# Issuing a tile's projections ahead of the previous tile's transposes, in the first layer and in both attention layers

**Profile.** How to read it: one execution, slowest core, us unless ns; L and a number is a source line. 1 busy time by engine, 2 the same in 40 slices (tenths; PEclk the granted TensorE clock), 3 DMA queues, 4 the chain that set the end, 5 groups by cost and what they waited for, 6 DMA issues and landing times.

```text
span 4355.2 us, 35238 instructions; the slowest of 8 cores (4291.7 to 4355.2 us)
## 1 busy us (share of the span) xinstructions
PE 2854.4 (66%) x10797; PEld 1069.5 (25%) x10940; DVE 1468.3 (34%) x2161; ACT 561.7 (13%) x860; POOL 516.6 (12%) x933
## 2 busy tenths in 40 slices
PE   2655656344577878538989954448787763799980
PEld 1211212111222222203333321112222220343430
DVE  2673333343423232432122124342232332322216
ACT  0011111001121211021000100102112112111101
POOL 3000000100000000024233310000000002333320
PEclk9877767666555555759898876665555575899995
DMA  6100000200000000067556520000000006655542
GB/s 104 15 0 10 8 10 8 44 0 0 1 0 1 1 0 1 10 91 88 73 67 82 65 39 0 0 1 0 1 0 1 1 10 90 85 83 80 82 65 96
DMA packets 136867, 143.15 MB, mean 33 GB/s; under 512 B 33436, under 2 KB 115356, under 8 KB 136688
## 3 DMA queue, kind: packets, MB, share of 16 engines
q0 software_dynamic: 129632, 128.01, 20.9%
q1 hardware_dynamic: 7056, 12.88, 0.9%
HBM read 249.90 MB, written 12.58 MB: 60 GB/s over the span
## 4 chain that ended last, share of the span: by engine, by line
PE 58%; DVE 21%; issue 7%; DMA 6%; ACT 4%; POOL 3%; DVEq 1%; another core or an unknown queue 0%; ACTq 0%; SPq 0%; POOLq 0%
PE pA L1013 6%; PE pQKV L498 5%; PE pG L1018 5%; PE pP L277 5%; PE pX3a L1069 4%; PE pX3b L1069 4%; PE pAV L689 3%; DVE g2f L298 2%; DMA W1g<-w_i 2%; PE pST L706 1%; PE pST L709 1%; PE pS L706 1%; PE pS L709 1%; PE pWo L786 1%; PE pS L623 1%
## 5 line engine op out<-in xcount | busy, mean ns | idle before, releaser
L1013 PE MATMUL pA<-HN,W1a 128*128 128x512 bf16 (+1 forms) x1380 | 363.5, 408 | 84.4 <-DMA W1g<-w_i 46.9
L1018 PE MATMUL pG<-HN,W1g 128*128 128x512 bf16 (+1 forms) x1382 | 353.5, 399 | 1.7 <-issue 0.2
L1037 DVE SCALAR_TENSOR_TENSOR HG<-pA,b1ac,scr 128x512 bf16<-128x512 f32 (+1 forms) x176 | 132.1, 750 | 589.6 <-ACT scr L1032 589.6
L995 POOL DMA_DIRECT2D W1a<-w_i x384 | 238.1, 620 | 733.6 <-PE pG L1018 711.6
L751 DVE CAST Arbc<-pS 64x512 bf16<-64x512 f32 x32 | 21.8, 682 | 696.5 <-PE pS L746 696.5
L999 POOL DMA_DIRECT2D W1g<-w_i x384 | 241.3, 629 | 29.7 <-issue 29.6
L498 PE MATMUL pQKV<-AQ,XT 128*128 128x512 bf16 x748 | 235.9, 485 | 11.9 <-DVE rope L474 9.4
L564 PE MATMUL pT<-k_cI,f16c 128*128 128x128 f16 x128 | 18.7, 300 | 330.1 <-DVE f16c L557 330.1
L1032 ACT ACTIVATE scr<-pG,b1gc 128x512 bf16<-128x512 f32 (+1 forms) x176 | 120.9, 687 | 880.5 <-PE pG L1018 762.0
L769 POOL DMA_DIRECT2D AO<-wo_i x8 | 4.3, 557 | 1903.5 <-DVE AoT L754 1903.5
L1013 PEld LDWEIGHTS pA<-HN,W1a 128*128 128x128 bf16 (+1 forms) x1408 | 142.5, 103 | 277.1 <-issue 166.8
(11 more groups left out here) (240 smaller groups left out, 3640.1 us busy)
## 6 DMA issues: line engine op xcount, KB each, us to landing
W1a<-w_i POOLq DMA_DIRECT2D x320, 128.0 KB, 7.0
W1g<-w_i POOLq DMA_DIRECT2D x320, 128.0 KB, 7.4
W2i<-w_i POOLq DMA_DIRECT2D x42, 256.0 KB, 16.9
wst<-Wqkv POOLq DMA_DIRECT2D x24, 256.0 KB, 3.7
AQ<-wqkv_i POOLq DMA_DIRECT2D x16, 384.0 KB, 15.5
XS<-x POOLq DMA_DIRECT2D x16, 256.0 KB, 14.9
x1h<-XS SPq DMA_DIRECT2D x16, 256.0 KB, 2.0
out<-of_sb SPq DMA_DIRECT2D x8, 512.0 KB, 3.2
```

What stands on the lines that cost most here:

```text
L995: E("ge", lambda e, j=j, b5=b5, wa=wa, l=l, bb=bb: e.dma_start(out=W1a[bb][:, 512 * j:512 * j + wa], in_=self.dw1[l, 128 * j:128 * (j + 1) ...
L1013: ins = e.matmul(pA[pp][0:wh, :], W1a[bb][:, 512 * j + 128 * i5:512 * j + 128 * i5 + wh], HNc[:, 512 * j:512 * (j + 1)], start=(j == 0), s ...
L1018: ins = e.matmul(pG[pp][0:wh, :], W1g[bb][:, 512 * j + 128 * i5:512 * j + 128 * i5 + wh], HNc[:, 512 * j:512 * (j + 1)], start=(j == 0), s ...
L1037: E("ve", lambda e, wh=wh, pc=pcglob, pp=pp: e.scalar_tensor_tensor(HG[0:wh, 512 * pc:512 * (pc + 1)], pA[pp][0:wh, :], b1ac[0:wh, pc:pc + ...
```

**Starting point.**

| of the kernel before | value |
|---|---|
| time, median of 2 runs | 4402.95 us (4364.53 to 4441.38) |
| the profiled execution: time, span | 4356.89 us, 4355.2 us |
| TensorE / VectorE / ScalarE busy | 66% / 34% / 13% of the span |
| phase A's tile loop | about 312 to 800 us |
| projection stages of the attention layers | from 839 us, and up to 2906 us |
| 2100 to 2200 us (FFN) | 351 matmuls, granted clock 0.80 |
| 2200 to 2300 us (FFN) | 376 matmuls, granted clock 0.94 |
| 1200 to 1700 us (attention scores) | granted clock 0.50 |

**Reference program.**

```python
qkv = x @ W_qkv.T + b_qkv;  q, k, v = split(qkv)
g   = sigmoid(x @ W_gate.T + b_gate)
x1  = layernorm(x + q * cumsum(k * v, axis=sequence) * g)
y   = x1
for l in range(2):
    h = shift_token(y)                       # upper half of the features from the token before
    q, k, v = split(h @ wqkv[l])             # 8 heads of 64
    q, k = rotary(l2norm(q) * qs), rotary(l2norm(k) * ks)
    y = y + local_attention(q, k, v, window=512) @ wo[l]
    h = layernorm(shift_token(y)) * lg + lb
    a, gt = split(h @ w1[l] + b1)
    y = y + (a * gelu(gt)) @ w2[l] + b2
out = layernorm(x1 + y)
```

**Patch.** In phase A the transposes of tile t-1 move behind the prefix sum of tile t, and the copy of them into XT stands in VectorE's list between the product with q and the gating of tile t. So the projections of tile t precede them in TensorE's list, and V of tile t waits for the copy of tile t-2 instead of t-1. In the attention layers the projections of tile t+1 are put before the chain and the transposes of tile t, and wait for the rotation of tile t-1, the last reader of their buffer.

```diff
-            w = [("ve", ve_ext[t - 1])] if t > 0 else []
+            if t >= 2:
+                w = [("ve", ve_ext[t - 2])]
+            elif t == 1:
+                w = [("ve", ve_kv[0])]
+            else:
+                w = []
             E("pe", lambda e, t=t: qkv_group(e, t, pP3, [4, 5], bqkv_r, WqkvT, 3072),
               wait=w, inc=[("pe", 1)])
...
             ve_t1[t] = C["ve"]
+            if t > 0:
+                ve_ext[t - 1] = self.transpose_tile_to_xt(
+                    t - 1, pP3, [("ve", ve_x1[t - 1]), ("ve", ve_kv[t])])
...
-            ve_ext[t] = self.transpose_tile_to_xt(
-                t, pP3, [("ve", ve_x1[t]), ("ve", ve_kv[t])])
+        ve_ext[NT - 1] = self.transpose_tile_to_xt(
+            NT - 1, pP3, [("ve", ve_x1[NT - 1])])
...
-        for t in range(NT):
+        def emit_mm(t):
             pq = pQKV[t % 2]
             w = [dq_done, ("ve", ve_qs2), db_rope]
             if t > 1:
-                w.append(("ve", ve_qkT[t - 2]))
+                w.append(("ve", ve_roped_by_t[t - 2]))
...
+        emit_mm(0)
+        for t in range(NT):
+            if t + 1 < NT:
+                emit_mm(t + 1)
+            emit_chain(t)
+            emit_tr(t)
```

More of the change, by code:

```diff
@@ L486, in layer_att @@
         ve_qkT = {}
-        for t in range(NT):
+        ve_roped_by_t = {}
+        pe_qkv_by_t = {}
+        def emit_mm(t):
             pq = pQKV[t % 2]
-            pt4 = pT4[t % 2]
             w = [dq_done, ("ve", ve_qs2), db_rope]
             if t > 1:
-                w.append(("ve", ve_qkT[t - 2]))
+                w.append(("ve", ve_roped_by_t[t - 2]))
             def mmqkv(e, t=t, pq=pq):
@@ L503, in layer_att, with emit_chain @@
             E("pe", mmqkv, wait=w, inc=[("pe", 1)])
-            pe_qkv = C["pe"]
+            pe_qkv_by_t[t] = C["pe"]
+        def emit_chain(t):
+            pq = pQKV[t % 2]
+            pe_qkv = pe_qkv_by_t[t]
             E("ve", lambda e, t=t, pq=pq: e.tensor_copy(
@@ L558, in layer_att, with emit_tr @@
                     f16c[:, sl], f16c[:, sl], f16b[:, sl], op=OP.add))
-            ve_roped = C["ve"]
+            ve_roped_by_t[t] = C["ve"]
+        def emit_tr(t):
+            pt4 = pT4[t % 2]
             def trq(e, pt4=pt4):
@@ L567, in trq @@
                 return ins
-            w = [("ve", ve_roped)]
+            w = [("ve", ve_roped_by_t[t])]
             w.append(("ve", ve_qkT[t - 2]) if t > 1 else ("ve", ve_qs2))
```

**After the run.** Change in run time: -9.7%.

The changed kernel takes 3916.55 us (median of 11 runs, 3904.35 to 3988.34); the kernel before, run beside it, takes 4356.24 us (median of 10 runs). The ratio is 0.9027, 95% interval 0.8986 to 0.9068: 424 us less of 4356 (406 to 442 by the interval). It leaves out the runs in which one die had a lower granted clock and took longer, so it isn't quite that of the two medians (0.899).

What follows compares the result with a forecast made beforehand. Both stages were taken as bound by a serial loop, TensorE and VectorE idling in turn. Savings of 190 and 213 us, 403 less perhaps 20, took 4403 to about 4000, then 3985 us; range 3890 to 4090.

Steps and rivals of the forecast that it cites:

- VectorE's 7.1 us wait per tile: Attention layers: projections fit under the vector chain, so VectorE's wait goes, 15 times in each of two layers: 213 us.
- the loop's new length: Phase A's tile loop: taken as 18 us per tile, 12.7 us less, 15 times, is 190 us.
- a TensorE-bound loop of 20.0 us: Phase A: prefix sum 3.7 us, transposes 1.0 and projections 15.3 make the tile's loop 20.0 us.
- The way to the other side: Whole kernel: strongest way for the forecast to fail, ending at about 4345 us; within 2% 0.04, slower 0.02.
- a slow clock throughout phase A: Phase A, part of the failing case: all at the slow clock, saving only 25 us.
- a lower clock in the FFN stages: FFN stages, some 1100 us, in the failing case: 351 instead of 376 matmuls in 100 us, costing 75 us.
- new waits in the attention layers: Attention layers, in the failing case: half of their gain is lost to new waits.
- The prediction's three stages: Phase A and the two attention layers: 190 and 213 us less, in sum 403 us.
- the stages' edges: Edges of the changed stages: perhaps 20 us of the 403 us gain is lost there.
- Its last sum: Whole kernel: 403 us less perhaps 20 us at the edges, from 4403 to about 4000 us.
- the lower profiled time: Whole kernel before the change: its lower time in the profile argued for somewhat less than 4000, so 3985 us.

**Why the prediction was right.**

**The main cause.** Before, TensorE's list held each tile's transposes ahead of the next tile's projections. The transposes wait for the vector chain, and the vector chain of the next tile waits for the projections, so the two engines took turns. With the projections ahead, they work side by side: phase A's tile went from 30.67 to 17.10 us and the attention layers' tile from 20.36 to 13.40 us. On core 0 the three stages lose 192.5, 101.3 and 103.3 us, together 397 of the 410 us by which its span shrank. With phase A's part alone the kernel took 0.953 of its time before and with the attention part alone 0.954, about 203 and 198 us less of 4326.5. The Trainium skill, page Perfetto Trace Analysis, section Optimization Strategy, advises interleaving stretches whose most-contended engine differs; this case agrees, at the scale of single tiles (30.67 to 17.10 us).

**The attention layers: right, at the forecast size.** The prediction took VectorE's 7.1 us wait per tile away, 15 times in two layers: 213 us. Measured: 205 us on core 0, since 6.96 us per tile went. The projections do fit under the vector chain, with some 4 us to spare on TensorE, and no new wait came. That the projections also wait for an earlier reader of their buffer doesn't matter: with the old, later wait the stages took 215 to 217 us instead of 218 to 219, so there too the order made the gain.

**Phase A: right; the loop's new length a little too long.** The prediction put the projections straight behind the transposes, found a TensorE-bound loop of 20.0 us at the mixture of clocks seen before and about 17.5 with every matmul at the fast level (its own terms, 3.7 + 1.0 + 13, add up to 17.7), and took 18 for a clock that would mostly stay up. Measured: 17.10 us in the steady state, because all 54 projection matmuls run at the fast level of 2.4 GHz (8 in 1.90 us; granted clock 1.00 on all eight cores from 430 to 580 us). A few tiles at the start still ran slowly on five cores, so the loop lost 193 to 203 us where 190 were forecast. V's later wait belongs to the new order and can't be tried apart from it: with V waiting for the copy of tile t-1, which now comes after the product made from V, neither could start.

**How much of it was the clock.** Keeping TensorE busy with unused matmuls in the old order brought phase A's loop from 461 to 422 us: 39 us. The whole change brought it to between 258 and 269. So about four fifths are the overlap; the clock is a bonus that the overlap brings along, since it removes the 10.64 us idle gap after which the projections began slowly (8 in 3.59 us; with the gap filled they began at the fast level in the old order too). The split holds for the clock as it was before. No run held the clock down in the new order; an estimate from the slow rows (54 matmuls of 0.45 us behind 4.7 us of prefix sum and transposes) gives 29 us per tile there, hardly less than 30.67, so the full gain needs both.

**The way to the other side didn't come about.** The prediction named a slow clock throughout phase A, a lower clock in the FFN stages and new waits in the attention layers, which would have ended at 4345 us. Phase A's clock rose from 0.72 over the loop to 0.95 on core 0 (331 to 793 us before, 326 to 594 after), and the copy of v in the attention layers lost its wait without a new one. With the whole change the first FFN stage took 566 to 579 us on six cores and 630 and 636 on cores 7 and 6; before it took 583 to 641.

**The terms that were mis-sized.** The prediction's three stages came to 403 us; they measured 397 to 406, by core. It took 20 us off for the stages' edges; none show (from phase A's loop to the first attention layer it took 47.7 us before and 46.7 after). Its last sum doesn't come out: 4403 - 403 + 20 is 4020 and not the 4000 that it names, and the step from there to 3985 is a guess from the lower profiled time. That guess was sound, since ten runs put the kernel before at 4356 and not at 4403, the median of two. But it makes the forecast reduction, 4403 - 3985 = 418 us, one that no term explains, and that it lies within the measured 406 to 442 is luck in part. The absolute time came out 68 us lower; the start accounts for 47 of them.

**What stays open.** The three stages explain 397 to 406 us, by core, where the interval goes from 406 to 442. The spans of the single cores narrow this. The fastest core of each run, in the median over the runs, took 4278.5 us before (the seven runs beside those of the parts), 4070.3 with phase A's part alone, 4076.1 with the attention part alone and 3875.0 with the whole change: 208, 202 and 404 us less. So on the fastest core the stages account for the gain and the parts add up to it. What goes beyond is in the slowest core, which sets the time, and most likely in the first FFN stage, which the change doesn't touch: over all cores of the six profiles it took from 564 to 644 us. Whether the change moves that stage's clock at all isn't settled; with each part alone, and with the extra matmuls in the old order, some cores took 564 to 570 us.

**What to carry to other kernels.**

In a loop in which two engines wait for each other once per tile, add up the two waits of one tile: here 10.64 and 13.87 us of 30.67, an alternation, and the new period can be computed from the rows as the longer of the two engines' own chains, with the step at which they still meet (here the product, for which TensorE waits 1.79 us) counted in both. Look then at the order of the lists, not only at buffers: one instruction that waits for the slow chain holds back all independent work behind it. When a gap on TensorE closes, price the matmuls at the fast level too, but check with a filler how much of the gain that is; here it was a fifth at the clock seen before.

**What the runs showed that was not expected.**

The same short wait had different effects on different cores. In the second tile of phase A, core 0 waited 1.79 us and its next projections ran at the slow level. Timeline of core 0, after:

```profile
343.63 0.38 PE L348 MATMUL pP<-scr,k_cU 128*128 128x512 bf16 x1 [1.79 <-DVE scr L339]
...
347.82 3.44 PE L277 MATMUL pP<-WqkvT,XT 128*128 128x512 bf16 x8
```

Core 2 waited as long at the same place, and stayed at the fast level (its row says 2.01 us, but only 7 of the 8 matmuls before it are on record, and the eighth takes up some 0.2 us of that):

```profile
347.10 0.38 PE L348 MATMUL pP<-scr,k_cU 128*128 128x512 bf16 x1 [2.01 <-DVE scr L339]
...
349.76 1.90 PE L277 MATMUL pP<-WqkvT,XT 128*128 128x512 bf16 x8
```

The windows from 345 to 405 us (busy us by engine; the granted clock stands third from the end) say the same, core 0 first at 0.84:

```profile
345.00:405.00 60.00, 54.63 (x204) 18.89 (x203) 32.33 (x42) 10.46 (x15) 0.00 (x0) 0.84 0.04 14
```

and core 2 at 1.00:

```profile
345.00:405.00 60.00, 52.11 (x233) 19.45 (x236) 37.81 (x47) 10.46 (x15) 0.00 (x0) 1.00 0.04 14
```

The loop's length follows: it is 258.1 or 258.2, 265.9, or 268.9 us, both with the whole change and with phase A's part alone. With the whole change 4 or 5 of its projection matmuls took over 0.5 us on the three cores with the shortest loop, 25 or 26 on those with 265.9 us, and 32 on core 0, none of them after 410 us. Later in the loop, with the same waits, the granted clock is 1.00 on all eight cores (430 to 580 us). The Trainium skill, page TensorE: Matmul & The Clock Gate, section Part 1, says that the monitor behind this clock runs on its own and doesn't restart with the kernel, so that the number of slow matmuls varies between runs; the difference between the two cores (3.44 and 1.90 us for eight matmuls behind the same wait) fits that. No run here shows the monitor itself.
